# GpSimd's multiplication by e ahead of the remainder, VectorE's statistics in another slot, and f and g from one matmul

**Trace summary.** How to read it: one execution, slowest core, us unless ns; L and a number is a source line. 1 busy time by engine, 2 the same in 40 slices (tenths; PEclk the granted TensorE clock), 3 DMA queues, 4 the chain that set the end, 5 groups by cost and what they waited for, 6 DMA issues and landing times. The chain is left out here.

```text
span 2609.6 us, 32556 instructions
## 1 busy us (share of the span) xinstructions
PE 2411.3 (92%) x9620; PEld 1282.6 (49%) x9620; DVE 1790.2 (69%) x2236; ACT 1242.4 (48%) x1615; POOL 1546.1 (59%) x906
## 2 busy tenths in 40 slices
PE   8869999999999999999999967999999999987674
PEld 4424444444444444444444325676676767753454
DVE  7775666766676666766676334888888888879213
ACT  3304334334433434333433426777777777746320
POOL 0006666666666666666666644888888888875000
PEclk9959999999999999999999988999999999988895
DMA  5622221222222222222132211111111111003378
GB/s 163 192 59 67 76 80 57 75 77 80 61 69 80 81 69 61 74 80 77 52 84 63 61 53 35 28 36 37 36 36 28 36 37 36 28 23 130 134 261 263
DMA packets 174388, 200.70 MB, mean 77 GB/s; under 512 B 23433, under 2 KB 108241, under 8 KB 172561
## 3 DMA queue, kind: packets, MB, share of 16 engines
q1 hardware_dynamic: 150080, 178.76, 23.6%
q10 hardware_dynamic: 24208, 20.72, 2.6%
HBM read 159.18 MB, written 40.11 MB: 76 GB/s over the span
## 5 line engine op out<-in xcount | busy, mean ns | idle before, releaser
L492 PE MATMUL att<-probs,hv_tiles 128*128 128x512 f32 x2048 | 1018.9, 619 | 0.0
L579 ACT ACTIVATE probs<-scores 128x1024 f32<-128x1024 f32 x512 | 524.5, 1025 | 862.0 <-PE scores L487 862.0
L613 DVE TENSOR_REDUCE part_max<-side 128x1 f32<-128x1024 f32 x494 | 604.2, 1223 | 417.3 <-PE side L469 417.3
L605 POOL TENSOR_TENSOR sums<-sums,pair_sum 128x1024 f32<-128x1024 f32 x128 | 301.6, 2356 | 441.3 <-DVE pair_sum L631 441.3
L602 POOL TENSOR_TENSOR sums<-sums,probs 128x1024 f32<-128x1024 f32 x224 | 527.9, 2357 | 22.0 <-ACT probs L579 0.5
L492 PEld LDWEIGHTS att<-probs,hv_tiles 128*128 128x128 f32 x2048 | 347.4, 189 | 372.9 <-issue 372.0
L994 POOL TENSOR_TENSOR ve_low<-v_sb,ve_high 128x1024 fp32r<-128x1024 f32 x128 | 308.5, 2410 | 89.8 <-ACT ve_high L938 89.8
L1070 DVE TENSOR_REDUCE t_all<-parts 128x128 f32<-128x1152 f32 x128 | 289.2, 2259 | 3.3
L487 PEld LDWEIGHTS scores<-g_cols,f_tiles 50*128 50x128 f32 x1024 | 95.5, 183 | 390.3 <-issue 366.5
L487 PE MATMUL scores<-g_cols,f_tiles 50*128 50x512 f32 x1024 | 258.1, 500 | 2.1 <-DVE part_max L613 1.4
L989 POOL TENSOR_TENSOR v_sb<-v_sb,e_tok 128x1024 f32<-128x1024 f32 x128 | 243.3, 1901 | 2.8 <-ACT e_tok L950 2.8
(11 more groups left out here) (163 smaller groups left out, 3037.8 us busy)
## 6 DMA issues: line engine op xcount, KB each, us to landing
hv_tiles<-hv_scratch SPq DMA_DIRECT2D x128, 256.0 KB
w_sb<-in_L_ffn_weight SPq DMA_DIRECT2D x32, 1024.0 KB, 7.8
f_tiles<-f_scratch SPq DMA_DIRECT2D x256, 100.0 KB
f_all<-f_scratch SPq DMA_DIRECT2D x32, 384.0 KB, 6.4
xin<-in_x SPq DMA_DIRECT2D x32, 256.0 KB, 3.1
hv_scratch<-hv ACTq DMA_DIRECT2D x32, 256.0 KB, 3.6
x_res<-in_x SPq DMA_DIRECT2D x16, 512.0 KB, 4.8
y_scratch<-y_out SPq DMA_DIRECT2D x16, 512.0 KB, 5.2
```

Source lines behind the costliest of these rows:

```text
L492: done = nc.tensor.matmul(att[i][:, BANKS[h]], hv_tiles[slot][:, s * P:(s + 1) * P], probs[s][:, BANKS[h]], start=first, stop=final)
L579: nc.scalar.activation(probs[s][:], scores[:], ACT.Exp).then_inc(exped, 1)
L605: nc.gpsimd.tensor_tensor(sums[i][:], sums[i][:], pair_sum[:], ALU.add).then_inc(summed, 1)
L613: nc.vector.tensor_reduce(part_max[at // SET][:, at % SET, c:c + 1], source[:], AX.X, ALU.max).then_inc(side_free, 1)
```

**Timings so far.**

| | before |
|---|---|
| time, median of 3 (lowest, highest) | 2612.82 us (2612.07, 2612.88) |
| time of the profiled execution | 2611.57 us |
| span of the profiled execution | 2609.6 us |
| projection, its chunks, by the timeline | about 10 to 126 us, 3.6 us a chunk |
| busy in 70 to 130 us | PE 51.94, VectorE 47.91, ScalarE 17.69 us; DMA share 0.70, 195 GB/s |
| prefix, by the timeline | about 1590 to 2345 us |
| busy in 1900 to 2000 us (prefix) | PE 98.41, VectorE 85.83, ScalarE 78.40, GpSimd 86.32 us; clock 1.00 |

**Reference program.**

```
x: (4, 64, 64, 128)
# layer 0: attention over the 4096 positions of each image
f = x @ Wq; g = x @ Wk (16 wide); hv = x @ Wv
x = gamma * (softmax(f g^T) applied to hv) + x
# layer 1: on tokens t (4 x 4096 x 128)
k, v = silu(layernorm(t) @ W_kv^T)           # 8 heads of 128
s = q . k;  m_A = cummax(s);  e = exp(s - m_A)
t = t + mean over heads of cumsum(e * v) / cumsum(e)
# then experts: a softmax over the tokens per expert, top 8, a two-layer FFN, added back
```

**Patch.** In `project` the weights of f and g stand in one tile, g's from column 64 on, so that one matmul makes f in rows 0 to 47 and g in rows 64 to 111 of one PSUM bank; one copy rounds both, and the two splits stay. In `prefix` GpSimd's multiplication stands ahead of the remainder in every slot, and VectorE's statistics of the loaded tokens, which stood in slot 0 of group n for group n+2, stand in slot 3 of group n for group n+3.

```diff
 def project(p):
...
                 pe.wait_ge(xt_ready, done(n))
                 pe.wait_ge(f_split, n + 1)
-                nc.tensor.matmul(f_ps[i][0:R, :], p.wf[:], xt[i][:], start=True, stop=True).then_inc(f_made, 1)
                 pe.wait_ge(g_split, n + 1)
-                nc.tensor.matmul(g_ps[i][0:R, :], p.wg[:], xt[i][:], start=True, stop=True).then_inc(g_made, 1)
+                nc.tensor.matmul(fg_ps[i][0:p.UPPER + R, :], p.wfg[:], xt[i][:], start=True, stop=True).then_inc(fg_made, 1)
...
             def run(n, i, half):
-                dve.wait_ge(f_made, n + 1)
-                nc.vector.tensor_copy(f_high[i][:], f_ps[i][0:R, :]).then_inc(f_rounded, 1)
-                dve.wait_ge(g_made, n + 1)
-                nc.vector.tensor_copy(g_high[i][:], g_ps[i][0:R, :]).then_inc(g_rounded, 1)
-                dve.wait_ge(f_rounded, n + 1)
+                dve.wait_ge(fg_made, n + 1)
+                nc.vector.tensor_copy(high[i][:], fg_ps[i][0:p.UPPER + R, :]).then_inc(fg_rounded, 1)
+                dve.wait_ge(fg_rounded, n + 1)
                 dve.wait_ge(f_stored[i], DMA * (half + 1))
-                nc.vector.scalar_tensor_tensor(f_rows[i][0:R, :], f_ps[i][0:R, :], p.low_f[:], plain(f_high[i][:]),
+                nc.vector.scalar_tensor_tensor(f_rows[i][0:R, :], fg_ps[i][0:R, :], p.low_f[:], plain(high[i][0:R, :]),
                                                ALU.mult, ALU.subtract).then_inc(f_split, 1)
-                dve.wait_ge(g_rounded, n + 1)
...
                 nc.vector.scalar_tensor_tensor(
-                    rows, g_ps[i][0:R, :].rearrange("r (t q) -> r t q", q=P), p.low_g[:],
-                    plain(g_high[i][:]).rearrange("r (t q) -> r t q", q=P), ALU.mult, ALU.subtract).then_inc(g_split, 1)
+                    rows, fg_ps[i][G_ROWS, :].rearrange("r (t q) -> r t q", q=P), p.low_g[G_ROWS, :],
+                    plain(high[i][G_ROWS, :]).rearrange("r (t q) -> r t q", q=P), ALU.mult, ALU.subtract).then_inc(g_split, 1)
...
 # prefix, GpSimd
                 if tt == 1 and is_group(n + 2):
                     deviation(n + 2)
+                if is_tile(j - 1):
+                    multiply_e(j - 1)
                 if is_tile(j - 2):
                     split_ve(j - 2)
-                if is_tile(j - 1):
-                    multiply_e(j - 1)
...
 # prefix, VectorE
             def measure(m):
                 dve.wait_ge(y_in_loaded[m % 2], DMA * (m // 2 + 1))
+                wait(dve, "stats_made", m)
...
-                if tt == 0 and is_group(n + 2) and n + 2 > 0:
-                    measure(n + 2)
-                    aggregate(n + 2)
+                if tt == 3 and is_group(n + 3) and n + 3 > 0:
+                    measure(n + 3)
+                    aggregate(n + 3)
```

More of the change, by code:

```diff
@@ L77, in prepare @@
     p.ones = p.const("ones", [P, P])
-    p.wf = p.const("wf", [C, PARTS * D])
-    p.wg = p.const("wg", [C, PARTS * D])
+    p.UPPER = P // 2
+    p.wfg = p.const("wfg", [C, p.UPPER + PARTS * D])
     p.wv = p.const("wv", [C, C])
     p.low_f = p.const("low_f", [PARTS * D, 1])
-    p.low_g = p.const("low_g", [PARTS * D, 1])
+    p.low_g = p.const("low_g", [p.UPPER + PARTS * D, 1])
     p.gamma = p.const("gamma", [P, 1])
@@ L88, in prepare @@
         steps = sb("steps", [PARTS * D, 3])
+        low = sb("low", [PARTS * D, 1])
         loaded = p.sem("prep_loaded")
@@ L118, in _ @@
             nc.vector.tensor_copy(p.low_f[:], steps[:, 1:2])
-            nc.vector.tensor_tensor(p.low_g[:], steps[:, 0:1], steps[:, 1:2], ALU.subtract).then_inc(stepped, 1)
+            nc.vector.memset(p.wfg[:, PARTS * D:p.UPPER], 0.0)
+            nc.vector.tensor_tensor(low[:], steps[:, 0:1], steps[:, 1:2], ALU.subtract).then_inc(stepped, 1)
             dve.wait_ge(stepped, 1)
-            nc.vector.tensor_tensor(p.low_g[:], p.low_g[:], steps[:, 2:3], ALU.add)
+            nc.vector.tensor_tensor(low[:], low[:], steps[:, 2:3], ALU.add).then_inc(stepped, 1)
+            dve.wait_ge(stepped, 2)
+            nc.vector.tensor_copy(p.low_g[p.UPPER:p.UPPER + PARTS * D, :], low[:])
         @block.scalar
@@ L127, in _ @@
             for part in range(PARTS):
-                cols = slice(part * D, (part + 1) * D)
-                nc.scalar.mul(p.wf[:, cols], wq[:], -1.0 if part < 2 else 1.0)
-                nc.scalar.mul(p.wg[:, cols], wk[:], -1.0 if part % 2 == 0 else 1.0)
+                first = part * D
+                nc.scalar.mul(p.wfg[:, first:first + D], wq[:], -1.0 if part < 2 else 1.0)
+                nc.scalar.mul(p.wfg[:, p.UPPER + first:p.UPPER + first + D], wk[:], -1.0 if part % 2 == 0 else 1.0)
 def project(p):
@@ L145, in project @@
         xt = [sb(f"xt{i}", [P, BANK]) for i in range(2)]
-        f_high = [sb(f"f_high{i}", [R, BANK], F32R) for i in range(2)]
-        g_high = [sb(f"g_high{i}", [R, BANK], F32R) for i in range(2)]
+        high = [sb(f"fg_high{i}", [p.UPPER + R, BANK], F32R) for i in range(2)]
         f_rows = [sb(f"f_rows{i}", [KR, BANK], F32R) for i in range(2)]
         hv = [sb(f"hv{i}", [P, BANK]) for i in range(2)]
-        g_rows = sb("g_rows", [R, B * N], F32R)
+        g_rows = sb("g_rows", [p.UPPER + R, B * N], F32R)
+        G_ROWS = slice(p.UPPER, p.UPPER + R)
         xt_ps = [ps(f"xt_ps{i}", [P, BANK]) for i in range(2)]
-        f_ps = [ps(f"f_ps{i}", [P, BANK]) for i in range(2)]
-        g_ps = [ps(f"g_ps{i}", [P, BANK]) for i in range(2)]
+        fg_ps = [ps(f"fg_ps{i}", [P, BANK]) for i in range(2)]
         hv_ps = [ps(f"hv_ps{i}", [P, BANK]) for i in range(2)]
@@ L157, in project @@
         xt_ready = p.sem("xt_ready")
-        f_made, g_made, hv_made = p.sem("f_made"), p.sem("g_made"), p.sem("hv_made")
-        f_rounded, g_rounded = p.sem("f_rounded"), p.sem("g_rounded")
+        fg_made, hv_made = p.sem("fg_made"), p.sem("hv_made")
+        fg_rounded = p.sem("fg_rounded")
         f_split, g_split = p.sem("f_split"), p.sem("g_split")
@@ L197, in store_g @@
                 sp.wait_ge(g_split, done((b + 1) * CHUNKS - 1))
-                sp.dma_start(p.g_d[:, bass.ds(at, N)], plain(g_rows[:, bass.ds(at, N)])).then_inc(g_stored, DMA)
+                sp.dma_start(p.g_d[:, bass.ds(at, N)], plain(g_rows[G_ROWS, bass.ds(at, N)])).then_inc(g_stored, DMA)
             load(0)
@@ L242, in run @@
             def run(n, i, half):
-                dve.wait_ge(f_made, n + 1)
-                nc.vector.tensor_copy(f_high[i][:], f_ps[i][0:R, :]).then_inc(f_rounded, 1)
-                dve.wait_ge(g_made, n + 1)
-                nc.vector.tensor_copy(g_high[i][:], g_ps[i][0:R, :]).then_inc(g_rounded, 1)
-                dve.wait_ge(f_rounded, n + 1)
+                dve.wait_ge(fg_made, n + 1)
+                nc.vector.tensor_copy(high[i][:], fg_ps[i][0:p.UPPER + R, :]).then_inc(fg_rounded, 1)
+                dve.wait_ge(fg_rounded, n + 1)
                 dve.wait_ge(f_stored[i], DMA * (half + 1))
-                nc.vector.scalar_tensor_tensor(f_rows[i][0:R, :], f_ps[i][0:R, :], p.low_f[:], plain(f_high[i][:]),
+                nc.vector.scalar_tensor_tensor(f_rows[i][0:R, :], fg_ps[i][0:R, :], p.low_f[:], plain(high[i][0:R, :]),
                                                ALU.mult, ALU.subtract).then_inc(f_split, 1)
-                dve.wait_ge(g_rounded, n + 1)
                 b, c = n // CHUNKS, n % CHUNKS
-                rows = g_rows[0:R, bass.ds(b * N, N)].rearrange("r (q t) -> r t q", t=p.NT)
+                rows = g_rows[G_ROWS, bass.ds(b * N, N)].rearrange("r (q t) -> r t q", t=p.NT)
                 rows = rows[:, bass.ds(c * TILES, TILES), :]
                 nc.vector.scalar_tensor_tensor(
-                    rows, g_ps[i][0:R, :].rearrange("r (t q) -> r t q", q=P), p.low_g[:],
-                    plain(g_high[i][:]).rearrange("r (t q) -> r t q", q=P), ALU.mult, ALU.subtract).then_inc(g_split, 1)
+                    rows, fg_ps[i][G_ROWS, :].rearrange("r (t q) -> r t q", q=P), p.low_g[G_ROWS, :],
+                    plain(high[i][G_ROWS, :]).rearrange("r (t q) -> r t q", q=P), ALU.mult, ALU.subtract).then_inc(g_split, 1)
             chunks(dve, run)
```

**After the run.** The kernel now needs 4.6% more time.

| | before | after |
|---|---|---|
| time, median of 4 | 2612.45 us | 2734.76 us (2729.25 to 2736.03) |
| ratio, 95% interval | | 1.0465 (1.0447 to 1.0483) |
| span of the profiled execution | 2609.6 us | 2734.3 us |
| last store of g in the projection issued at | 126.1 us | 110.7 us |
| first to last copy of e_tok (31 intervals) | 718.7 us | 858.5 us |

`e_tok` is the group's exponentials picked out by token; ScalarE copies it once a group, and its copies mark the groups. A usual group is the usual interval between two of them. The change costs 122.3 us. The projection ended 15.4 us earlier, and the prefix between its first and last e_tok took 139.8 us longer. The attention between them kept its length (first and last `att` matmul 15.5 and 15.7 us earlier), and what stands behind the prefix kept its length within 1 us.

What follows compares the result with a forecast made beforehand. In the prefix TensorE was taken to have almost no idle time, so any new wait costs in full. From 2612.8 us, +90 for the wait and -17 for the projection gave 2686 us, range 2664 to 2704.

Steps and rivals of the forecast that it cites:

- The wait of TensorE by way of e_tok: Prefix, slot 1 of each group: TensorE opens slot 2 2.9 us later; 31 groups, +90 us.
- moving VectorE's statistics: Prefix: shortens VectorE's part of the chain to e_tok, but ScalarE's queue sets when e_tok is copied; counted as nothing.
- GpSimd's new order in the three other slots: Prefix: hides the rounding behind the multiplication, where TensorE waited a few tenths at most.
- The projection: One fp32 matmul pair goes, 33.6 us in all; chunk from 3.6 to 3.0 to 3.1 us: -17 us.
- The other side: Prefix: ScalarE copies e_tok early enough, 0.6 us per group gained; with the projection 2577 us; chance of faster 0.06.

**Why the prediction named the right wait and too small a price.**

The main cause of the measured outcome: in slot 1 of each group GpSimd multiplies the group's first tile by e before it makes the remainder `ve_low` of an older tile. The multiplication has to wait for e_tok of the same group (its exponentials by token, copied by ScalarE once a group), so TensorE, which needs the remainder to open slot 2, stands idle for 3.5 us, and then runs part of slot 2 at half clock. Over the prefix's 31 intervals the wait cost 87 us and the half clock 53 us. With the old order put back in slot 1 alone the kernel took 2593.14 us, against 2734.76 with the change and 2609.47 before; with the new order in slot 1 alone, put into the kernel before, it took 2749.19 against 2610.03.

- The wait of TensorE by way of e_tok, forecast at +90 us, was right in mechanism and size. The forecast had TensorE open slot 2 2.9 us later (multiplication 1.90 and remainder 2.41 us behind e_tok). From the opening of slot 0 to that of slot 2 it took 12.39 us before (1911.41 to 1923.80) and 15.32 us after (1899.32 to 1914.64): 2.9 us. With the wait kept and filled with matmuls, so that the clock stays up, the 31 intervals between copies of e_tok took 805.5 us against 718.2 with the old order in every slot: 87 us for the wait alone.
- What the forecast left out is the term that made it miss its range. It counted a wait of TensorE as its length, and took slots 2 and 3 to run as before. After the wait the granted clock is 0.50 for 2 us and 0.69 for two more, and slot 2 takes 7.73 us in place of 6.3; in about one group of six, after the same wait, the lower clock lasts longer and slot 2 takes 9.1 us. Filling the wait with 14 matmuls whose result nobody uses took the kernel from 2734.76 to 2683.44 us: the half clock cost 47 us by the ratios to before, and 53 us by the intervals between copies of e_tok (858.5 and 805.5 us). The Trainium skill (TensorE: Matmul & The Clock Gate, part 1, on the HAM clock gate) says that half rate is the default and that the gate sets the clock by how busy the engine has been. The trace agrees: 0.50 right after the idle stretch, 1.00 once the engine had worked again, and 1.00 from 1700 to 2200 us of the kernel before, where it hardly idled.
- That moving VectorE's statistics would bring nothing was right, and so was the reason given, that ScalarE's queue sets when e_tok is copied. With f and g in one matmul the kernel took 2594.32 us without the move and 2594.05 with it. The move let the running sum start 1.0 us earlier, yet e_tok was copied 10.5 us after the opening of slot 0 in both. In the changed kernel's trace TensorE had picked e at 1881.14 us, but ScalarE went without a gap from the silu of v (1879.73) over the rounding and two silus of k, and copied e_tok at 1882.53. TensorE's wait for the running sum goes and one for the remainder takes its place, 25.8 us in 500 in place of 12.1.
- That GpSimd's new order in the three other slots would bring a few tenths of a us a group at most was right: 2593.14 us with it, 2594.05 without.
- The projection, forecast at -17 us, gave 15.4 us on the trace and 15.2 us measured alone. Its chunk was put at 3.0 to 3.1 us; 116 us for 32 chunks became 101 us, 3.1 to 3.2 us a chunk. VectorE's three operations take 0.69 + 0.74 + 1.12 us, near the 2.5 us of the forecast. They were not the bound: between 10 and 106 us the DMA share is 0.72 and VectorE is busy 77.9 of 96 us, and both it and TensorE wait in turn for transfers and for ScalarE's `xt`. Which of these sets the chunk is not shown.
- The other side, 2577 us if TensorE never waited for e_tok, did not come about: even with slot 1's order restored and everything else kept, 2593 us is what remains, and all of that gain is the projection's.

The sum by what was measured: 87 us of waiting at full clock and 53 us of half clock between the first and the last e_tok, less 15 us of the projection, make 125 us; the spans of the two profiled executions differ by 124.7 us.

**What to carry to other kernels.**

Before an instruction is moved ahead on an engine that works in order, list what each of the two waits for, in every phase of the period and not in the usual one: here the exchange was harmless in three slots of four, and in the fourth it put a wait for the newest data ahead of work on old data. Where TensorE is the full engine, a stall that comes back every period is to be priced with the stretch of half clock behind it, here 1.7 us on top of 2.8 (53 and 87 us over 31 intervals). Taking one wait of an engine away brings nothing when the next one ends when it did before: the running sum came 1.0 us earlier, the remainder did not, and TensorE opened slot 2 at the same time.

**What the runs showed of the hardware.**

- A wait of 3.5 us of TensorE once in 27.7 us halved its granted clock each time (1.00 to 0.50). Waits of 2.6 to 2.9 us, with the new order in slot 1 alone put into the kernel before, did too, but for one: 0.93 over 500 us, the same mean as with the full change, but 1.00 from 1625 to 1631 us around a wait of 2.74 us, and slot 2 took 6.3 us there. How long the lower clock then lasted varied with the wait unchanged: slot 2 took 7.7 to 7.9 us in most groups, and 8.8 to 9.2 in about one of six.
- 14 matmuls with unused results in each wait kept the granted clock at 1.00, and made the kernel about 50 us faster, although the wait stayed as long.
- In the projection the matmul with 112 result rows took 0.59 us in 31 of its 64 records, as the ones with 48 rows did in 93 of 128. Its mean of 0.68 us, against 0.61 to 0.63, has eight records of 0.76 to 1.19 us in it, five of them at a granted clock of 0.50 (over 10 to 106 us it was 0.96, and 1.00 before); the mean of the others is 0.63. So one matmul for f and g together cost little more than one of the two.
- GpSimd worked in the order of its program: it did nothing for 3.45 us, up to 1882.83, although ScalarE's rounding, the last operand of the remainder behind the multiplication, was finished at 1881.66, 1.2 us before the multiplication could start. The Trainium skill (TensorE: Matmul & The Clock Gate, section on the architectural detail of the array) has it that "GPSIMD is per-Q7 strict FIFO", and this trace, which shows the engine as a whole and not its single cores, agrees with the order by that 1.2 us.
